# Two pairs of score banks in turn in the last attention of a four-stage sandwich kernel

## What was changed

In the last second attention alone, the steps' scores go to the pair T and the pair P in turn, by the parity of the step counted over all groups; VectorE's mask and maximum follow. The pair P was that of the feed-forward's products, and becomes one tensor of two banks. Queries, which were transposed into Y0 and P0 there, go to Y0 and O.

```diff
@@ def spare(s, alone)
     if alone:
-        return "Y0", "P0"
+        return "Y0", "O"
     return ("P0", "P1") if i >= 8 else ("Y0", ("P1", "P0")[i % 2])
@@ banks
-        pairs_ = {n: ctx.enter_context(nc.psum_tensor("ps_" + n, [P, 2, 512], F32)) for n in "TE"}
-        ps = {n: pairs_[n[0]][:, int(n[1]), :] if n[0] in "TE" else ...
+        pairs_ = {n: ctx.enter_context(nc.psum_tensor("ps_" + n, [P, 2, 512], F32)) for n in "TEP"}
+        ps = {n: pairs_[n[0]][:, int(n[1]), :] if n[0] in "TEP" else ...
...
-        psT, psE = pairs_["T"], pairs_["E"]
+        psE = pairs_["E"]
...
+        def score_pair(c, g, x_):
+
+            return "P" if c == NB - 1 and (g * NQUAD + x_) % 2 else "T"
@@ VectorE, step
+                    psS = pairs_[score_pair(c, g, x_)]
                     nh = len(STEPS1[x_][0][1])
-                    corner = psT[:, :, :].rearrange(...)
+                    corner = psS[:, :, :].rearrange(...)
...
                         last = dve.reduce_max(row_max[...],
-                                              psT[:, :, at:at + len(ns) * w].rearrange(...), AX_X)
+                                              psS[:, :, at:at + len(ns) * w].rearrange(...), AX_X)
@@ TensorE, scores
-                dst = fill_both(TB, max_done.need(c, g, x_))
+                dst = fill_both(PB if score_pair(c, g, x_) == "P" else TB, max_done.need(c, g, x_))
```

More of the change, by code:

```diff
@@ L401, in build @@
         BANKS = ("P0", "P1", "T0", "T1", "E0", "E1", "Y0", "O")
-        pairs_ = {n: ctx.enter_context(nc.psum_tensor("ps_" + n, [P, 2, 512], F32)) for n in "TE"}
-        ps = {n: pairs_[n[0]][:, int(n[1]), :] if n[0] in "TE" else ctx.enter_context(nc.psum_tensor("ps_" + n, [P, 512], F32))
+        pairs_ = {n: ctx.enter_context(nc.psum_tensor("ps_" + n, [P, 2, 512], F32)) for n in "TEP"}
+        ps = {n: pairs_[n[0]][:, int(n[1]), :] if n[0] in "TEP" else ctx.enter_context(nc.psum_tensor("ps_" + n, [P, 512], F32))
               for n in BANKS}
-        psT, psE = pairs_["T"], pairs_["E"]
+        psE = pairs_["E"]
         PB, TB, EB, YB, OB = (("P0", "P1"), ("T0", "T1"), ("E0", "E1"), ("Y0", "O"), ("E0", "E1"))
         FB = TB + EB
+        def score_pair(c, g, x_):
+            return "P" if c == NB - 1 and (g * NQUAD + x_) % 2 else "T"
         def down_bank(n, q, t):
@@ L1590, in step @@
                     dve.wait_ge(*pads.need(c, 0))
+                    psS = pairs_[score_pair(c, g, x_)]
                     nh = len(STEPS1[x_][0][1])
-                    corner = psT[:, :, :].rearrange("p b (n s) -> p b n s", n=nh)[:, :, :, (4 // nh - len(STEPS1[x_])) * P:512 // nh]
+                    corner = psS[:, :, :].rearrange("p b (n s) -> p b n s", n=nh)[:, :, :, (4 // nh - len(STEPS1[x_])) * P:512 // nh]
                     dve.wait_ge(*score1.need(c, g, x_))
@@ L1602, in step @@
                         last = dve.reduce_max(row_max[:, g % 2, block, heads_of(ns)].rearrange("p (b n) -> p b n", n=len(ns)),
-                                              psT[:, :, at:at + len(ns) * w].rearrange("p b (n s) -> p b n s", s=w), AX_X)
+                                              psS[:, :, at:at + len(ns) * w].rearrange("p b (n s) -> p b n s", s=w), AX_X)
                     last.then_inc(*max_done.hit(c, g, x_))
```

## The program it belongs to

```python
x = x + _layernorm(_L0_attn_ref(_layernorm(x), ...))   # lightning attention, 16 heads
x = x + _layernorm(_L0_ffn_ref(_layernorm(x), ...))    # silu feed-forward
x = x + _layernorm(_L1_attn_ref(_layernorm(x), ...))   # causal softmax attention
x = x + _layernorm(_L1_ffn_ref(_layernorm(x), ...))    # recursive row steps, gate, broadcast

def _L1_attn_ref(x, wq, wk, wv, wo):                    # H = 32 heads of 16, HKV = 8
    ...
    scores = jnp.einsum('bhtd,bhsd->bhts', q, k) / math.sqrt(HD)
    scores = scores + jnp.triu(jnp.full((T, T), -jnp.inf), k=1)
    attn = jax.nn.softmax(scores, axis=-1)
    y = jnp.einsum('bhts,bhsd->bhtd', attn, v)
    ...
    return y @ wo.T
```

## The kernel as it stood

| | before |
|---|---|
| time, median of 3 (lowest to highest) | 3887.0 us (3881.91 to 3887.86) |
| profiled execution: its own time / its span | 3883.3 us / 3881.6 us |
| TensorE matmul busy | 3567.7 us (92%) |
| VectorE busy | 2526.7 us (65%) |
| ScalarE busy | 1490.6 us (38%) |
| GpSimd busy | 1497.3 us (39%) |
| granted TensorE clock, mean | 0.971 |

### Its profile

One profiled execution on the slowest core, in us unless ns is written; L12 is line 12 of the kernel. 1 busy time (PEld: TensorE's weight loads), 2 busy tenths in 40 slices (PEclk: granted clock), 3 DMA queues, 4 the chain that ended last, 5 costly groups with the idle time before them and its releaser, 6 DMA issues.

```text
span 3881.6 us, 50937 instructions
## 1 busy us (share of the span) xinstructions
PE 3567.7 (92%) x18408; PEld 2641.9 (68%) x18408; DVE 2526.7 (65%) x4046; ACT 1490.6 (38%) x2317; POOL 1497.3 (39%) x1834
## 2 busy tenths in 40 slices
PE   7878999999999999999999999999999999977664
PEld 5756786687767886687767776687767776654321
DVE  6755677567764776567765776577765776466348
ACT  5523433434252534434243434344253434315123
POOL 3421552246323552245323552255223642232128
PEclk9989999999999999999999999999999999987789
DMA  6567533254334533353325443454325442332304
GB/s 252 180 224 276 193 125 142 99 217 158 131 104 171 188 120 136 132 200 136 139 102 201 158 145 111 158 184 141 136 91 209 142 162 82 120 111 77 137 23 154
DMA packets 173797, 578.98 MB, mean 149 GB/s; under 512 B 14727, under 2 KB 14983, under 8 KB 168174
## 3 DMA queue, kind: packets, MB, share of 16 engines
q1 hardware_dynamic: 169854, 568.38, 40.8%
q10 hardware_dynamic: 3696, 7.34, 0.5%
HBM read 490.21 MB, written 84.93 MB: 148 GB/s over the span
## 4 chain that ended last, share of the span: by engine, by line
PE 58%; DVE 22%; issue 8%; POOL 6%; ACT 3%; DMA 3%; SPq 0%; DVEq 0%; ACTq 0%; POOLq 0%
PE ps_P L1937 21%; PE ps_Y L1937 9%; PE ps_E L1937 6%; PE ps_O L1937 4%; PE ps_O L2174 4%; PE ps_T L2143 3%; PE ps_T L1937 3%; PE ps_E L2157 2%; DVE roped L1397 2%; DVE pf L1459 2%; DVE row_max L1602 2%; DVE ps_T L1595 2%; DVE stats L1363 1%; DVE roped L1391 1%; POOL X L863 1%
## 5 line engine op out<-in xcount | busy, mean ns | idle before, releaser
L1937 PE MATMUL ps_P<-XnT_hi,w_ring 128*128 128x512 f32 x3328 | 1071.9, 403 | 41.6 <-DVE hf L1622 12.9
L1937 PEld LDWEIGHTS ps_P<-XnT_hi,w_ring 128*128 128x128 f32 x3328 | 601.0, 190 | 210.6 <-issue 74.2
L1937 PE MATMUL ps_P<-XnT_lo,w_ring 128*128 128x512 f32 x1664 | 654.3, 393 | 0.0
L980 POOL TENSOR_TENSOR hT_lo<-hf,hT_hi 128x512 fp32r<-128x512 f32 x128 | 164.6, 1286 | 873.7 <-ACT hT_hi L1051 873.7
L1203 ACT ACTIVATE probs<-ps_E 128x1024 f32<-128x1024 f32 x320 | 327.9, 1025 | 388.1 <-PE ps_E L2157 387.6
L870 POOL TENSOR_TENSOR pT_lo<-pf,pT_hi 128x512 fp32r<-128x512 f32 x256 | 346.1, 1364 | 302.6 <-ACT pT_hi L1051 302.6
L1602 DVE TENSOR_REDUCE row_max<-ps_T 128x2 fp32r<-128x768 f32 (+3 forms) x448 | 399.9, 916 | 11.0
L1595 DVE TENSOR_TENSOR ps_T<-ps_T,mask 128x512 f32<-128x512 f32 (+1 forms) x320 | 188.3, 588 | 309.7 <-PE ps_T L2143 308.2
L1937 PEld LDWEIGHTS ps_P<-XnT_lo,w_ring 128*128 128x128 f32 x1664 | 314.8, 189 | 69.9
L1937 PE MATMUL ps_Y<-w_big,hT_hi 128*128 128x512 f32 x848 | 313.3, 415 | 14.4 <-POOL hT_lo L980 8.7
L881 POOL TENSOR_TENSOR sines<-swapped,sinT 128x512 f32<-128x512 f32 x160 | 224.3, 1402 | 172.2 <-ACT swapped L1051 166.0
(11 more groups left out here) (313 smaller groups left out, 7366.3 us busy)
## 6 DMA issues: line engine op xcount, KB each, us to landing
w_ring<-split_dram SPq DMA_DIRECT2D x412, 512.0 KB, 3.5
w_big<-split_dram SPq DMA_DIRECT2D x64, 2048.0 KB, 7.7
dec<-decay SPq DMA_DIRECT2D x32, 1024.0 KB, 5.1
split_dram<-w_ring SPq DMA_DIRECT2D x58, 512.0 KB, 4.3
split_dram<-w_big SPq DMA_DIRECT2D x36, 512.0 KB, 4.4
wo1w<-split_dram SPq DMA_DIRECT2D x8, 2048.0 KB, 7.7
gatew<-split_dram SPq DMA_DIRECT2D x7, 2048.0 KB, 11.2
X<-raw_f SPq DMA_DIRECT2D x46, 256.0 KB, 4.6
```

Of the source, the lines that this page charges most:

```text
L980: pool.tensor_tensor(hT[1][:, m % IC, :], hf[:, m % 2, :], hT[0][:, m % IC, :].bitcast(F32), ALU.subtract).then_inc(*h_lo.hit(n, m))
L1937: last = pe.matmul(dst, stat[s_], mov[m_], start=first_ and k == 0, stop=last_ and k == n - 1, **kw)
```

## Expected

Score products waiting 25.7 us for row maxima were taken to bound the last second attention, with TensorE close behind. Eight groups at 1.3 us, 10.4 us, plus 1 to 2 us at the start: 3887 - 12 = 3875 us, between 3863 and 3886.

## Measured

The edit hardly moved the run time (-0.49%).

| | before | after |
|---|---|---|
| time, median (lowest to highest) | 3887.86 us (3881.91 to 3898.88) | 3869.93 us (3866.3 to 3871.13) |
| ratio of times | | 0.9951, 95% interval 0.994 to 0.9962 |
| profiled execution: span | 3881.6 us | 3868.6 us |
| TensorE / VectorE / ScalarE busy | 3567.7 / 2526.7 / 1490.6 us | 3565.9 / 2526.1 / 1491.5 us |
| granted TensorE clock, mean | 0.971 | 0.973 |

The kernel became 17.9 us faster by the medians, 0.49% by the ratio.

The account below looks back on a forecast made before the run.

Parts of the forecast that it names:

- TensorE's own work limits the middle groups: Key groups of the last second attention: 14.7 us falls to 13.4 us, as TensorE's own order still holds 12.4 us.
- the start adds only 1 to 2 us: Start of the last second attention, where gate products stand between the scores: may add 1 to 2 us of gain.
- TensorE keeps its clock: Last second attention: TensorE's own order was put at 12.4 us a group at the present clock, 0.73 to 0.86.
- ties of bank Y0 hold the rest: Queries' transposes into Y0 wait for VectorE's division of earlier values; at worst the score wait moves there, part of 3892 us.
- bank O is nearly free: Query copy out of the second bank ended at 3519.88, value product began at 3519.90; at worst 4.8 us slower over eight groups.
- nothing behind the attention takes the gain back: Everything after the last second attention hangs on it in series, so the saving should reach the end: 3875 us.

## Review

### Why the prediction was right, and which term was too small

Measured were 17.9 us of gain (15.0 us when the change was measured again) where 12 us were forecast, 3869.93 us where 3875 us were, inside the range. Three stretches of the attention are told apart here: the start, its first 13 of 40 steps; the middle, the next four key groups; and the tail, the last seven steps and what follows them.

**The main cause.** With one pair of banks each score product waited until VectorE had taken the maximum of the step before. With two pairs that wait fell from 27.8 to 2.9 us over the attention, and the attention became some 22 us shorter on the mean of the profiles. That it is the second pair was shown by parts: moving the queries to bank O alone left the time where it was (ratio 1.0002, 0.9993 to 1.0011), while alternating the pairs in the start, the middle or the tail alone shortened just that stretch, by about 11.6, 5.2 and 5.4 us, and the kernel by 8.7, 6.4 and 2.8 us.

**That TensorE's own work limits the middle groups, 14.7 to 13.4 us each: right.** They took 13.8 us in the profile, TensorE being busy 12.2 us of it, and the mean of the middle over all profiles fell by 5.2 / 4 = 1.3 us a group, as forecast. What holds the rest of a group is another wait than forecast, the one for the exponential (below).

**That the start adds only 1 to 2 us to the 1.3 us a group: the step that was mis-sized.** With three groups that made about 5 to 6 us for the start; its window shrank by 11.6 us, and two pairs there alone made the kernel 8.7 us faster. The size of a middle group was carried over to a stretch that it did not describe. In the start the exponentials begin only late and no value product runs yet: TensorE was busy only 27.35 us of 43.96 us, and 12.4 us of all its 27.8 us of waits for the maximum lay there. With two pairs 2.9 us of them were left, and VectorE's masks and maxima set the pace: in the timeline of the kernel after VectorE works from 3466.10 to 3488.05 us with a single listed wait, of 0.28 us. The tail was undersized in the same way, at one group's 1.3 us: it shrank by 5.4 us and was worth 2.8 us by the medians (1.2 to 7.8 us by the ratio).

**That TensorE keeps its clock: taken for granted, and not so in the start.** The prediction took TensorE's work at the clock of before. In the start TensorE was busy 26.9 to 27.9 us in the four profiles with one pair and no added products, and 22.7 to 23.9 us in the three with two; the products are the same, so this is clock, some 4 us of the start's 11.6 us. In the timeline of the kernel before, a gate product (L1937: the gate's matrix products stand between the first score products) comes right behind a score product that waited 2.15 us, and starts at half speed:

```profile
3464.16 0.62 PE L2143 MATMUL ps_T<-KT,QT 64*128 64x384 f32 x4 [2.15 <-DVE row_max L1602]
...
3465.30 0.63 PE L1937 MATMUL ps_E<-w_big,XnT_lo 128*128 128x512 f32 x1
3465.73 1.05 PE L1937 MATMUL ps_E<-w_big,XnT_hi 128*128 128x512 f32 x2
...
3467.84 0.40 PE L1937 MATMUL ps_E<-w_big,XnT_lo 128*128 128x512 f32 x1
3468.08 0.62 PE L1937 MATMUL ps_E<-w_big,XnT_hi 128*128 128x512 f32 x2
```

The matmul at 3465.30 holds TensorE for 0.43 us (the next begins then), an equal one at 3467.84 for 0.24 us: the two levels of the clock, 1.2 and 2.4 GHz. The Trainium skill, page "TensorE: Matmul & The Clock Gate", section "A second HAM failure mode: psum-queue depth-cycling", reports of another kernel, whose products cycle through PSUM banks, that frequent short idle gaps between groups of products made the clock swing between its levels. This trace agrees: with the gaps the clock swings as shown, and a gate product's matmul takes 548 ns on the mean, after the change 403 ns. But the clock alone is not the gain: with one pair and TensorE's waits filled by products that nothing reads, the clock of the start rose from 0.72 to 0.88, and neither the start (44.5 us) nor the time (ratio 1.0003, 0.9994 to 1.0012) became shorter. The added products held up some steps themselves, by an estimated 4.7 us, so a part of that size may be the clock's; how the start's gain divides exactly between wait and clock stays open.

**That ties of bank Y0 hold the rest, and at the worst take all the waits over: did not happen.** The queries' transposes wait 0.2 us there. What takes over is the single pair E: the wait for the exponential rose from 8.0 to 17.5 us, and in the middle 11.1 us of waits for the maximum gave way to 6.9 us of it. Not all of it is the pair's: the longest, 4.7 us in the start, had the gate's activation and two table loads on ScalarE ahead of it. Whether a second pair E would win the rest was not tried; all eight banks are in use.

**That bank O is nearly free: right.** With the queries in it and nothing else changed the time was 3886.67 us against 3885.11 us, a ratio of 1.0002 (0.9993 to 1.0011).

**That nothing behind the attention takes the gain back: right.** In the two profiles first compared the row steps took 108.6 and 114.9 us, but in six more profiles 111.5 to 112.1 us whatever the length of the attention. What stays open is a smaller gap: the attentions of the profiles differ by some 22 us, the medians by 15 to 18 us; the ratios' intervals, 12 to 23 us, allow both.

### What to carry to other kernels

A wait that falls on every step of a loop is not worth the same in every part of it: cut the loop into its filling, its steady part and its draining, and read busy time and waits from each. Here a third of the steps, where exponentials and value products had hardly begun, held half of the gain. Banks of a phase that has ended are a free second buffer; look then for the next single one (here the pair E, whose waits grew by 9.5 us), which takes part of the gain back. A profile against a profile mixes in chance, as the 6.3 us of the row steps: pair them with medians before a stretch is explained.

### What was not expected of the hardware

TensorE's clock fell although every gap was short: in the start of the kernel before, no wait of TensorE for the maximum was longer than 2.2 us and the one for the exponential was 2.9 us, yet the granted clock was 0.72, against 0.88 with the same waits partly filled. And the same instructions of the row steps took 108.6 to 114.9 us from one execution to another, at a clock of 0.83 to 0.78.
